# A reordered setup, flags made in the projection's first step, and tiles asked for earlier, in a fused long-convolution and ternary-FFN layer

**Profiler page.** How to read it: one execution, slowest core, us unless ns; L and a number is a source line. 1 busy time by engine, 2 the same in 40 slices (tenths; PEclk the granted TensorE clock), 3 DMA queues, 4 the chain that set the end, 5 groups by cost and what they waited for, 6 DMA issues and landing times.

```text
span 905.4 us, 25914 instructions
## 1 busy us (share of the span) xinstructions
PE 844.2 (93%) x9920; PEld 701.3 (77%) x9921; DVE 629.2 (69%) x1042; ACT 470.7 (52%) x694; POOL 236.7 (26%) x245
## 2 busy tenths in 40 slices
PE   8558999999999996999999999999989999999996
PEld 3247888888888874878888888778878888788996
DVE  6845889889989974556665565565566556666886
ACT  6544777777777773444444444444443444444221
POOL 2515456556556501111111112110111011210000
PEclk9769999999999998999999999999999999999999
DMA  7561242242243129576878767767787867852895
GB/s 212 162 206 71 106 170 98 97 168 106 94 163 114 71 99 298 114 168 173 172 149 200 174 161 162 174 163 165 144 188 174 175 126 167 200 113 59 227 320 170
DMA packets 90527, 142.03 MB, mean 157 GB/s; under 512 B 12829, under 2 KB 70574, under 8 KB 89454
## 3 DMA queue, kind: packets, MB, share of 16 engines
q1 hardware_dynamic: 71358, 101.72, 47.3%
q0 software_dynamic: 7728, 28.05, 9.6%
q10 hardware_dynamic: 11392, 11.62, 3.9%
HBM read 97.39 MB, written 43.97 MB: 156 GB/s over the span
## 4 chain that ended last, share of the span: by engine, by line
PE 47%; issue 15%; POOL 13%; DVE 7%; DMA 7%; ACT 2%; POOLq 1%; SPq 0%; DVEq 0%; ACTq 0%
PE py L1324 12%; PE pp L1305 12%; PE pf L1274 10%; POOL lead L509 9%; DMA lead<-filters 6%; PE pf L1280 2%; PE py L1361 2%; PE py L1292 2%; POOL norms L495 2%; DVE r_lo L1110 1%; DMA tokens<-xnT_hbm 1%; DVE r L1105 1%; DVE pp L1095 1%; POOL norms L503 1%; PE pp L468 1%
## 5 line engine op out<-in xcount | busy, mean ns | idle before, releaser
L1324 PEld LDWEIGHTS py<-vwin,lead 64*64 64x64 f32 x5120 | 133.3, 133 | 33.4 <-issue 33.4
L1212 ACT ACTIVATE r_hi<-r 128x512 fp32r<-128x512 f32 x128 | 80.8, 631 | 146.1 <-DVE r L1105 146.1
L1324 PE MATMUL py<-vwin,lead 64*64 64x128 f32 (+4 forms) x5120 | 147.1, 265 | 8.3 <-DMA lead<-filters 7.9
L1110 DVE TENSOR_TENSOR r_lo<-r,r_hi 128x512 fp32r<-128x512 f32 x128 | 107.1, 836 | 67.2 <-ACT r_hi L1212 67.1
L1207 ACT ACTIVATE r<-pf,fscale 128x512 f32<-128x512 f32 x128 | 87.9, 687 | 115.0 <-PE pf L1280 114.9
L1305 PE MATMUL pp<-wproj,r_hi 128*128 128x256 f32 x512 | 135.0, 296 | 7.7 <-DVE r_lo L1110 3.9
L1274 PE MATMUL pf<-tokens,split_a 128*128 (+1 forms) x512 | 140.3, 395 | 0.0
L1305 PE MATMUL pp<-wproj,r_lo 128*128 128x256 f32 x512 | 127.2, 282 | 0.0
L509 POOL TENSOR_SCALAR lead<-lead,norms 128x256 f32<-128x256 f32 x64 | 116.1, 1826 | 3.4 <-POOL norms L503 3.4
L1305 PEld LDWEIGHTS pp<-wproj,r_hi 128*128 128x128 f32 x512 | 96.4, 188 | 22.8 <-issue 6.5
L667 DVE SCALAR_TENSOR_TENSOR xc<-ctrl,taps,xc 128x512 f32<-128x512 f32 x128 | 96.8, 776 | 18.8 <-ACT xc L741 18.1
(11 more groups left out here) (180 smaller groups left out, 1544.4 us busy)
## 6 DMA issues: line engine op xcount, KB each, us to landing
lead<-filters SPq DMA_DIRECT2D x128, 320.0 KB, 6.1
xnT_hbm<-split_b SPq DMA_DIRECT2D x32, 512.0 KB, 3.2
tokens<-xnT_hbm POOLq DMA_DIRECT2D x30, 512.0 KB, 7.2
lead<-in_attn_x SPq DMA_DIRECT2D x16, 512.0 KB, 3.9
gc_hbm<-xc SPq DMA_DIRECT2D x16, 512.0 KB, 2.6
GC<-gc_hbm SPq DMA_DIRECT2D x32, 256.0 KB, 6.6
out<-GC ACTq DMA_DIRECT2D x16, 512.0 KB, 5.8
GC<-in_attn_x POOLq DMA_DIRECT2D x9, 512.0 KB, 11.5
```

Source lines behind the costliest of these rows:

```text
L1110: dve.tensor_tensor(r_lo[j][:, :], r[j][:, :], r_hi[j][:, :].bitcast(F32), ALU.subtract).then_inc(r_split, 1)
L1212: act.activation(r_hi[j][:, :], r[j][:, :], ACT.Copy).then_inc(r_hi_done, 1)
L1324: last = pe.matmul(py[g % 2][q * BW:(q + 1) * BW, side, l, :, A:NB], tile[rows, q * PAIR + l, j * BW:(j + 1) * BW], vwin[g % 2][rows, q, l ...
```

**Timings so far.**

| | before |
|---|---|
| median of 3 runs | 912.62 us |
| the profiled execution's own time | 907.12 us |
| its span | 905.4 us |
| TensorE busy | 844.2 us (93%) |
| VectorE busy | 629.2 us (69%) |
| ScalarE busy | 470.7 us (52%) |
| GpSimd busy | 236.7 us (26%) |
| mean granted clock of TensorE | 0.976 |
| first matmul of the projection | 62.91 us into the span |

**Computes.**

```python
xn = layernorm(x)
proj = xn @ in_proj_w + in_proj_b            # 256 -> 768
v = proj[..., :256]
for i in range(2):                           # two orders
    ctrl = proj[..., (i + 1) * 256:(i + 2) * 256]
    h = filter(freqs[i], mlp[i]) * exp(-abs(decay[i]) * t * L)   # [2048, 256], made by a small MLP
    v = causal_conv(v, h)                    # by FFT, along the sequence
    xc = depthwise_conv3(ctrl, conv_w[i]) + conv_b[i]
    v = v * (xc * sigmoid(xc @ gate_w[i] + gate_b[i]))
attn = v @ out_proj_w + out_proj_b

def bitlinear(x, w):                         # ternary weights, one scale a row
    scale = clip(mean(abs(w), axis=1), 1e-5)
    return x @ (clip(round(w / scale), -1, 1) * scale).T
hid = bitlinear(xn, w_fc) + gate * (xn @ v_.T @ fast_b.T @ u.T)  # 256 -> 1024, rank 16
out = x + attn + bitlinear(relu(hid) ** 2, w_proj)               # 1024 -> 256
```

**Modification.** In the setup, VectorE's work gets another order, the rank stacks go to GpSimd, the sums for the scales of `w_proj` to ScalarE, and the first tile of tokens is transposed and split there. Peaks and flags leave the setup: they are made in step -1 and step 0 of the projection, before the second tile is transposed. In the last but one step of the projection SyncE loads the first leading tile and the weights of the mix; the second leading tile and the tokens follow in the last step. In the mix a near tile waits for a signal of its own, `near_mm`, raised at the first matmul behind the convolution's near part; a middle tile still waits for `group_mm`. The last tile of the output is summed and stored in halves. `near_mm` starts at 2, as `group_mm` does.

```diff
+            pool.wait_ge(rank_in, 16 * RANK_LOADS)
+            pool.wait_ge(finv_ready, 1)
+            pool.tensor_tensor(uscaled, us[:, :, :], finv[:, :].unsqueeze(2).broadcast_to([P, HT, RANK]), ALU.mult).then_inc(uscale_step, 1)
+            pool.wait_ge(uscale_step, 1)
+            pool.tensor_copy(ustack, uscaled.unsqueeze(2).broadcast_to([P, HT, PARTS, RANK])).then_inc(uscale_step, 1)
+            pool.wait_ge(uscale_step, 2)
+            pool.tensor_tensor(ustack[:, :, 1, :], uscaled, ustack[:, :, 0, :].bitcast(F32), ALU.subtract).then_inc(ustack_ready, 1)
...
             statistics(dve, 0, 0, True)
             dve.wait_ge(fc_in, 16)
-            thresholds(fc_nat, fsc, fth, HT, D)
-            ternary(fc_nat, fc_tern, fth, HT)
-            dve.wait_ge(rank_in, 16 * RANK_LOADS)
-            link(dve.reciprocal(finv[:, :], fsc[:, :]))
-            link(dve.tensor_tensor(uscaled, us[:, :, :], finv[:, :].unsqueeze(2).broadcast_to([P, HT, RANK]), ALU.mult))
-            link(dve.tensor_copy(ustack, uscaled.unsqueeze(2).broadcast_to([P, HT, PARTS, RANK])))
-            dve.tensor_tensor(ustack[:, :, 1, :], uscaled, ustack[:, :, 0, :].bitcast(F32), ALU.subtract).then_inc(ustack_ready, 1)
-            filter_tile(0)
...
+            link(dve.tensor_reduce(fsc[:, :], fc_nat, AX.X, ALU.add, apply_absolute_value=True))
+            scales_of(fsc, fth, HT, D)
+            dve.reciprocal(finv[:, :], fsc[:, :]).then_inc(finv_ready, 1)
+            below(fc_nat, fc_tern, fth, HT, slice(0, D))
+            dve.wait_ge(filter_in, 16 * FILTER_LOADS)
+            link(dve.tensor_scalar(ndec[:, :], dec[:, :], -1.0, None, ALU.mult))
+            link(dve.tensor_tensor(ndec[:, :], ndec[:, :], dec[:, :], ALU.min))
+            dve.tensor_scalar(ndec[:, :], ndec[:, :], float(L), None, ALU.mult).then_inc(ndec_ready, 1)
+            above(fc_nat, fc_tern, fth, HT, slice(0, D))
+            for n in range(4):
+                filter_tile(n)
+            dve.wait_ge(psum_ready, KT)
+            scales_of(psc, pth, KT, HID)
+            dve.sem_inc(psc_ready, 1)
+            dve.wait_ge(xn_hi_done, 1)
+            dve.wait_ge(xnT_done, 1)
+            dve.tensor_tensor(xn[1][:, :, :], xnT[:, :, :], xn[0][:, :, :].bitcast(F32), ALU.subtract).then_inc(xn_split, 1)
+            for h in range(2):
+                cols = slice(h * HID // 2, (h + 1) * HID // 2)
+                below(pr_nat, pr_tern, pth, KT, cols)
+                above(pr_nat, pr_tern, pth, KT, cols)
...
+            act.wait_ge(down_in, 16)
+            for k in range(KT):
+                act.activation(junk[:, k, :], pr_nat[:, k, :], ACT.Abs, accum_out=psc[:, k:k + 1]).then_inc(psum_ready, 1)
+            act.wait_ge(xT_mm, 1)
+            act.activation(xn[0][:, :, :], x0T, ACT.Copy).then_inc(xn_hi_done, 1)
+            act.activation(xnT[:, :, :], x0T, ACT.Copy).then_inc(xnT_done, 1)
...
+            pe.wait_ge(xn_ready, 1)
             for k in range(KT):
-                for m in range(HT):
-                    last = pe.transpose(ps[:, 4 + 2 * k + m // 4, (m % 4) * P:(m % 4 + 1) * P], fc_tern[:, m, k * P:(k + 1) * P], ident[:, :])
-            last.then_inc(ternT_mm, 1)
+                for i in range(TT):
+                    last = pe.transpose(x0T[:, k, i * P:(i + 1) * P], x0[:, i, k * P:(k + 1) * P], ident[:, :])
+            last.then_inc(xT_mm, 1)
...
-                if s0 == NCH:
+                if s0 == NCH - 1:
                     sp.wait_ge(xT_mm, NCH)
-                    sp.wait_ge(v_mm, NCH)
                     sp.wait_ge(ctrl_mm, 4 * NCH)
                     for part in range(2):
                         sp.wait_ge(xn_saved[part], 16 * NCH)
                     load_ahead[0](sp)
+                if s0 == NCH:
+                    sp.wait_ge(v_mm, NCH)
+                    load_ahead[1](sp)
                     sp.wait_ge(gate_mm, 4 * NCH + KT)
-                    load_ahead[1](sp)
+                    load_ahead[2](sp)
...
+                def next_low():
+                    dve.wait_ge(xn_hi_done, s + 2)
+                    if s0 >= 0:
+                        dve.wait_ge(xn_saved[1], 16 * s + 16)
+                    if s0:
+                        dve.wait_ge(xnT_done, s + 2)
+                    dve.tensor_tensor(xn[1][:, :, :], xnT[:, :, :] if s0 else pT[:, :, :], xn[0][:, :, :].bitcast(F32), ALU.subtract).then_inc(xn_split, 1)
...
+                if s0 < 0:
+                    statistics(dve, 1, 1)
+                    for w in range(4):
+                        near_peak(w)
+                    dve.wait_ge(flag_step, 4)
+                    dve.wait_ge(far_summed, 4)
+                    dve.tensor_tensor(peaks[:, 0, :], peaks[:, 0, :], peaks[:, 1, :], ALU.max).then_inc(flag_step, 1)
+                    flags()
+                    return
...
+                if s0 == 0:
+                    next_low()
+                    statistics(dve, 2, 2)
...
+                if s0 < 0:
+                    for w in range(4):
+                        if w >= 2:
+                            act.wait_ge(far_summed, w - 1)
+                        part = hT[:, w, 0:FAR] if w < KT else hT[:, w, FAR_FROM:L]
+                        act.activation((xcf, spare)[w % 2][:, 0:FAR], part, ACT.Abs, accum_out=peaks[:, 1, w:w + 1]).then_inc(far_summed, 1)
+                    return
...
-                    if s0 >= 1:
+                    if s0 == 0:
+                        pe.wait_ge(flag_step, 5)
+                        for i in range(2):
+                            for w in range(4):
+                                last = pe.transpose(pT[0:1, i, w * P:(w + 1) * P], peaks[:, i, w:w + 1], ident[:, :])
+                        last.then_inc(peakT_mm, 1)
+                        next_transposed()
...
-                            wait_alone(sp, group_mm, G + 1, sp_passed)
+                            wait_alone(sp, group_mm if far else near_mm, G + 1, sp_passed)
                             load(T[g % 2], 0, NEAR, T_loaded[g % 2])
                         middle = sp.value_load(flag[0:1, bass.ds(G + 1, 1)], min_val=0, max_val=1)
                         with sp.If(middle > 0):
+                            wait_alone(sp, group_mm, G + 1, sp_passed)
                             load(Tmid[g % 2], NEAR, MID, mid_loaded[g % 2])
...
-            for p in (NCH - 2, NCH - 1):
-                summed(p)
+            summed(NCH - 2)
+            for h in range(2):
+                part = slice(h * TT // 2, (h + 1) * TT // 2)
+                buf = sums[(NCH - 1) % KEPT][:, part, :]
+                dve.wait_ge(out_mm, NCH + 2 + h)
+                dve.wait_ge(sum_loaded[NCH - 1 - KEPT], 16 * KT)
+                dve.tensor_tensor(buf, po[(NCH - 1) % 2][:, part, :], buf, ALU.add).then_inc(out_ready, 1)
...
-                            proj(*late[0])
-                        fc(it, 2 * g, m % 2)
+                            proj(*late[0], near_mm)
+                        fc(it, 2 * g, m % 2, None if late else near_mm)
...
+            def load_near(sp, g):
+                load_T(sp, T[g], 0, channels(0, g), 0, NEAR, T_loaded[g])
+
             def load_leading(sp):
-                for g in range(2):
-                    load_T(sp, T[g], 0, channels(0, g), 0, NEAR, T_loaded[g])
+                load_near(sp, 0)
```

More of the change, by code:

```diff
@@ L39 @@
 ITERS = NCH // ORDERS
-STORES = 9
+STORES = 10
 ROUND = 12582912.0
@@ L111, in setup_stage @@
         pth = sb("pth", [P, 2 * KT])
[L112 to L115, removed]
+        sigmoid_table = sb("sigmoid_table", [P, 1])
         ps = ctx.enter_context(nc.psum_tensor("ps_setup", [P, 8, 512], F32))
@@ L163, in _ @@
             load(b3s[:, :], bass.AP(b3.tensor, 0, [[1, P], [P, ORDERS * KT]]), filter_in)
+            load(us[:, :, :], u.rearrange("(m p) r -> p m r", p=P), rank_in)
             rows_in = in_w.rearrange("(k p) c -> p k c", p=P)
@@ L170, in _ @@
                      bass.AP(in_b.tensor, side * BW, [[0, BW], [P, KT], [1, BW]]), proj_in)
+            load(vs[:, :], v, rank_in)
+            load(fbT[:, :], fast_b.rearrange("i j -> j i"), rank_in)
+            load(gcol[:, :], bass.AP(gate.tensor, 0, [[0, P], [1, 1]]), rank_in)
             load_taps(sp)
@@ L188, in _ @@
             load(fc_t, tern.bitcast(F32), stored)
+            sp.wait_ge(srow_ready, 1)
+            load(scales, srow[0:1, :], small_stored)
             sp.wait_ge(vrank_ready, 1)
             load(v_t, vrank[:, :, :, :].bitcast(F32), small_stored)
-            sp.wait_ge(srow_ready, 1)
-            load(scales, srow[0:1, :], small_stored)
             sp.wait_ge(ranks_ready, 1)
             load(u_t, ranks.bitcast(F32), stored)
-            sp.wait_ge(proj_ready, 2)
-            load(proj_t, projT.rearrange("p (m d) -> p m d", m=HT), stored)
+            by_input_row = projT.rearrange("p (m d) -> p m d", m=HT)
+            for h in range(2):
+                ms = slice(h * HT // 2, (h + 1) * HT // 2)
+                sp.wait_ge(proj_ready, h + 1)
```

(153 more changed lines are left out.)

31 lines of the change are left out of this document (12 added, 19 removed).

**Effect.** The edit saved 3.3% of the run time.

| | before | after |
|---|---|---|
| median | 913.48 us (4 runs, 909.54 to 916.83) | 882.77 us (4 runs, 881.91 to 885.14) |
| ratio | 1 | 0.9667, 95% interval 0.9633 to 0.9701 |
| profiled execution's own time, its span | 907.12, 905.4 us | 882.74, 880.8 us |
| TensorE busy | 844.2 us (93%) | 837.3 us (95%) |
| mean granted clock | 0.976 | 0.992 |

What follows compares the result with a forecast made beforehand. TensorE sets the time, and its idle time can be saved: head 11, seam 3, mix 5 and tail 1.5 us, together 20.5 us off 912.6, so 892 us, with a range of 884 to 900.

Steps and rivals of the forecast that it cites:

- the head: Setup before the first projection matmul: filter tiles, flags and first-token work leaving or moving save 13 us, counted as 11.
- The filter tiles: Head: with statistics and ternary work filling VectorE's idle time and stacks on GpSimd, filter tiles end some 5 us earlier.
- The transposes, copies and split of the first tokens: Head: this work, done at 62.9 us before, moves into the setup and saves another 5 us.
- the flags: Head: the flags, done at 57.7 us before, leave the setup's chain, about 2.5 us of work.
- the reserve of 2 us: Head: the last stores on SyncE's queue may hold the stage's end, so 11 us are counted instead of 13.
- the seam: Between projection and mix: first tokens, a step earlier, land sooner; of TensorE's 7.1 us wait, 3 us are saved.
- The mix: Near tiles, costing TensorE 7.9 us in 7 waits, are asked for some 2.5 us earlier and save 5 us.
- the tail: End of the kernel: the last sum takes 1.23 us before its store; sum and store in halves save 1.5 us.
- The way to the other side: First step and mix: flags and far sums hold TensorE, tile loads collide with token loads; 915 us, called unlikely.
- this normalising: First projection step: GpSimd's normalising of the second tile should hide the returning peaks; no size given.

**Why the prediction was wrong.**

The direction was right; the size was not: 30.7 us were gained, 20.5 were forecast.

**The main cause of the measured gain is the head.** With the new setup and first step alone, and the loads of the mix and the tail as before, the kernel took 895.1 us against 912.8: 17.6 of the 30.7 us. The prediction counted 11, and this step failed. (The old signal for near tiles put back costs 6.6 us and the seam and tail 5.7, so the three parts make 29.9 of the 30.7 us; each price is a difference of medians and uncertain by some 3 us, by the intervals of the ratios.) The head's gains were put at 5, 2.5 and 5 us, which make 12.5 and were called 13, less 2 for stores. By term:

- The filter tiles should end 5 us earlier, since statistics and ternary work fill the 4.16 us in which VectorE waited for small loads, and the rank stacks go to GpSimd. Done alone, this gave 4.4 us (interval 0.5 to 6.7), the last filter tile ended 4.85 us earlier, and the first projection matmul moved by as much, from 62.91 to 58.06 us. This term held.
- The transposes, copies and split of the first tokens should leave the gap ahead of the projection, another 5 us. With them put back there, the kernel took 888.0 us instead of 882.8: 5.2 us. This term held too.
- For the flags 2.5 us were counted, less 2 since the last stores on SyncE's queue might hold the setup's end, so 0.5. This is the term that was mis-sized; it measured 5.4 us. With the filter tiles earlier alone, the projection stage's first transposes start at 53.46 us; with all of the change but the tokens' part they start at 48.10. Between these two kernels the end of VectorE's last setup instruction moves by 7.45 us, from 52.85 to 45.40, and the time from there to the next stage grows by 2.1 us, from 0.6 to 2.7. So the reserve of 2 us was fair (that the stores fill this time is read from their place ahead of the stage's start, and no run moved them), and what left VectorE's chain was three times what was counted. The sum had priced the flags' own instructions, 2.43 us, and not what went with them: the sum over `w_proj`, 2.27 us, now on ScalarE; 1.0 us of peaks; 0.48 us of diagonals; and 0.48 us in which VectorE waited for TensorE's transposes of the peaks. These shares, 6.7 us in all, were read from the trace of before and not measured one by one.
- Nothing was counted for the first steps of the projection, and they gave 2.3 us. Before, TensorE stood idle for 3.45 us ahead of the second tile's matmuls, at 78.2 us, and these matmuls ran at a mean granted clock of 0.76 of full speed, between the two levels of 1.2 and 2.4 GHz. After, they follow other matmuls at once and run at 1.00. They take 5.7 us instead of 7.3. Together with the 4.4, 5.2 and 5.4 us above this makes 17.3 of the head's 17.6 us. The windows of the two kernels, before and after (window, its length, busy us of PE, PEld, DVE, ACT and POOL, granted clock, DMA share, GB/s):

```profile
70.00:78.20 8.20, 4.75 (x74) 4.35 (x73) 2.68 (x4) 2.62 (x3) 2.22 (x2) 1.00 0.22 68
78.20:85.40 7.20, 7.20 (x24) 5.55 (x24) 4.43 (x18) 3.63 (x5) 4.91 (x9) 0.76 0.38 145
```

```profile
55.20:62.30 7.10, 5.64 (x81) 4.88 (x79) 4.75 (x15) 1.99 (x3) 2.10 (x2) 1.00 0.26 83
62.30:68.00 5.70, 5.70 (x28) 4.46 (x26) 3.70 (x13) 4.29 (x6) 4.50 (x8) 1.00 0.45 179
```

**The mix: 5 us forecast, 6.6 to 7.1 measured.** With the old signal put back the changed kernel took 889.4 us instead of 882.8; with the new signal alone the old kernel took 905.6 us instead of 912.8. The mechanism was right, since the waits for near tiles are gone. Two things about it were not seen. First, the profiled run of before was a short one: from the first near convolution to that of the last group it took 463.9 us, three other profiled runs with the old signal 468.5 to 471.4. It waited 7.9 us for near tiles and 1.4 us for nothing that the profile shows, the three others 6.6 to 10.4 and 3.7 to 5.5 us, so that it was the second kind above all of which it had less. Three with the new signal took 461.1 to 465.0. Second, the gain is net of a new loss. Waits for the low part of the hidden layer rose from 3.9 to 10.4 us, and each of the ten follows a VectorE instruction that an addition of the bias on GpSimd had held up. That the additions cause the waits is shown: without them the waits vanish, and the kernel takes 869.8 us instead of 882.8. With the near tiles asked for sooner, the tiles of x land in 7.5 us instead of 11.5, so the additions start at another place in the group. In the changed kernel 11 of the 16 hold up the square and 3 the making of the low part; before it was 4 and 11. Nine of the ten waits follow a held square, behind which the high and the low part must still be made. That this shift of place is what makes the additions cost more is read from these timelines; no run moved them alone.

**The seam and the tail: 4.5 us forecast, 5.7 measured.** With the loads of the mix and the tail as before the kernel took 895.1 us, with the old near signal alone 889.4. In the traces the seam between projection and mix gave 3.7 us (3 forecast): the first tokens no longer hold TensorE, VectorE's first signals of the stage do, for 3.4 us. The tail gave 2.6 us (1.5 forecast): the sum went from 1.23 to 0.69 us, and the rest from the end of that sum to the end of the span from 5.4 to 3.3 us, with a last store of half the size. Only the sum's part and little of the store's had been priced.

**The way to the other side did not come.** The prediction's counter-case was that flags, far sums and earlier loads would give the whole gain back. In the first projection step TensorE waits 1.5 us before the second tile's transposes. The flags' reductions end at 57.52 us there, but GpSimd's normalising of that tile ends only at 57.30, so the flags alone hold TensorE for 0.2 us; the prediction had said that this normalising would hide them. Token loads in the mix land sooner than before, 5.1 us in the median instead of 7.2.

**What to carry to other kernels.**

When work leaves a serial chain, walk the chain from its last unchanged instruction to its end and strike out everything that goes, on every engine, not only the instructions that the change is named for. Before a wait is priced from one profile, compare that run's own time with the median: here the profiled run lay 6.4 us under it, and hid most of what a load asked for earlier gives. And when a transfer lands sooner, look for what its consumer does to its neighbours: the additions that followed cost this kernel 13 us in all.

**What the runs showed of the hardware.**

An addition on GpSimd stops VectorE's square beside it rather than sharing with it. The timelines of GpSimd and of VectorE in the changed kernel:

```profile
579.75 2.39 POOL L1099 TENSOR_TENSOR GC<-GC,bo_row 128x1024 f32<-128x1024 f32 x1 [7.18 <-DMA GC<-in_attn_x]
```

```profile
578.70 1.22 DVE L1158 TENSOR_TENSOR GC<-pp,GC 128x1024 f32 x1
579.84 2.85 DVE L1163 TENSOR_TENSOR r<-r 128x512 f32<-128x512 f32 x1
583.38 0.69 DVE L1168 TENSOR_TENSOR r_lo<-r,r_hi 128x512 fp32r<-128x512 f32 x1 [0.69 <-ACT r_hi L1275]
```

The square starts 0.09 us behind the addition, ends 0.55 us behind its end (582.14), and takes 2.85 us where the mean without additions is 685 ns: it did its work after the addition. So it is with all eleven squares that an addition holds up in this trace: whether they start 0.09 or 1.34 us behind it, they end 0.54 to 0.56 us behind its end. TensorE then waited 1.72 us for the low part made from it. The Trainium skill, in SBUF — State Buffer, section "Summary: rules for kernel authors", says that when a VectorE operation has two SBUF inputs and a GpSimd operation reads SBUF, the second to issue waits in full until the first is done. By that rule the square would wait 2.30 us and then run its 0.69, 2.99 us; the trace agrees within 0.14 us. Sixteen such additions of 2.4 us are 38 us of GpSimd's time, and leaving them out was worth 13.0 us.
